# Reading run registers on VectorE: one read per run in the loop in place of three batches of six

**Profile.** How to read it: one execution, slowest core, us unless ns; L and a number is a source line. 1 busy time by engine, 2 the same in 40 slices (tenths; PEclk the granted TensorE clock), 3 DMA queues, 4 the chain that set the end, 5 groups by cost and what they waited for, 6 DMA issues and landing times.

```text
span 216.1 us, 3196 instructions
## 1 busy us (share of the span) xinstructions
PE 174.4 (81%) x1061; PEld 103.0 (48%) x1061; DVE 143.3 (66%) x248; ACT 57.8 (27%) x150; POOL 48.0 (22%) x73
## 2 busy tenths in 40 slices
PE   0199977777777777777888988999999997999993
PEld 0023211111111111111227785587999986999673
DVE  0699888888888888888995888895217342232224
ACT  2000000000000000000005876585245764666430
POOL 7000000000000000000020120006757777575500
PEclk9999999999999999999999999999999999999999
DMA  6999999999999999999993002004799999972153
GB/s 222 358 420 425 423 421 425 421 425 425 425 425 421 423 425 420 423 425 420 405 341 113 0 2 97 3 0 135 236 314 388 400 360 338 367 239 78 36 196 107
DMA packets 13886, 64.42 MB, mean 298 GB/s; under 512 B 2361, under 2 KB 4025, under 8 KB 9129
## 3 DMA queue, kind: packets, MB, share of 16 engines
q1 hardware_dynamic: 11650, 60.93, 71.6%
q0 software_dynamic: 1248, 2.56, 3.5%
q10 hardware_dynamic: 976, 0.79, 1.1%
HBM read 61.71 MB, written 2.56 MB: 297 GB/s over the span
## 4 chain that ended last, share of the span: by engine, by line
PE 43%; DMA 36%; DVE 11%; DVEq 2%; ACT 2%; issue 2%; POOL 1%; SPq 0%; POOLq 0%; ACTq 0%
DMA ring<-tiles_dram 30%; PE psum L918 10%; DVE ring L288 8%; PE psum L1089 7%; PE psum L1021 7%; PE psum L1029 6%; PE psum L1100 6%; DMA rest_tile<-rest_dram 3%; DMA t_rows<-t_dram,src 3%; DVEq L867 2%; PE psum L958 2%; PE psum L952 2%; PE psum L983 1%; DVE rest_tile L288 1%; PE psum L1041 1%
## 5 line engine op out<-in xcount | busy, mean ns | idle before, releaser
L288 DVE TENSOR_TENSOR ring<-ring 128x2048 f32<-128x2048 f32 (+2 forms) x44 | 89.7, 2058 | 13.1 <-DMA ring<-tiles_dram 13.0
L918 PE MATMUL psum<-ring 128*64 128x512 f32 x312 | 77.0, 617 | 23.2 <-DVE ring L288 23.0
L918 PEld LDWEIGHTS psum<-ring 128*64 128x64 f32 x312 | 20.0, 139 | 80.9 <-DVE ring L288 54.5
L550 ACT ACTIVATE g<-psum,w 128x128 f32<-128x128 f32 x92 | 26.3, 368 | 24.0 <-PE psum L1089 24.0
L462 ACT ACTIVATE h_rows<-psum 128x512 f32<-128x512 f32 x1 | 0.6, 597 | 111.4 <-PE psum L918 111.4
L438 POOL DMA_INDIRECT y_dram<-y_rows,dst x23 | 22.7, 989 | 13.5 <-DVE y_rows L842 9.5
L1089 PE MATMUL psum<-tb,w 128*128 128x128 f32 x184 | 24.6, 277 | 0.4 <-DVE tb L835 0.2
L1100 PE MATMUL psum<-w,g 128*128 128x128 f32 x184 | 24.4, 275 | 0.5 <-ACT g L550 0.5
L288 POOL TENSOR_TENSOR ring<-ring 128x512 f32<-128x512 f32 x1 | 1.7, 1721 | 102.9 <-DMA ring<-tiles_dram 102.9
L1089 PEld LDWEIGHTS psum<-tb,w 128*128 128x128 f32 x184 | 22.3, 192 | 1.1 <-issue 0.7
L1100 PEld LDWEIGHTS psum<-w,g 128*128 128x128 f32 x184 | 22.4, 192 | 0.7 <-DVE y_rows L842 0.7
(11 more groups left out here) (154 smaller groups left out, 115.9 us busy)
## 6 DMA issues: line engine op xcount, KB each, us to landing
ring<-tiles_dram SPq DMA_DIRECT2D x37, 1120.0 KB, 11.8
w<-routed_dram SPq DMA_DIRECT2D x23, 578.0 KB, 6.1
sw<-shared_dram SPq DMA_DIRECT2D x2, 512.0 KB, 12.1
ring<-tiles_dram SPq DMA_DIRECT2D x3, 256.0 KB, 10.7
ring<-tiles_dram SPq DMA_DIRECT2D x1, 608.0 KB, 10.7
ring<-tiles_dram SPq DMA_DIRECT2D x1, 512.0 KB, 11.6
t_dram<-h_rows SPq DMA_DIRECT2D x2, 256.0 KB, 2.0
y_dram<-y_rows,dst POOLq DMA_INDIRECT x23, 3.6
```

Of the source, the lines that this page charges most:

```text
L288: return eng.tensor_tensor(w, w, m, ALU.mult)
L550: n = eng.activation(g[:, b % 2, cols], banks[b % 2][:, cols], ACT.Gelu, bias=w[:, b % WRING, B1 + fb:B1 + fb + 1])
L918: return eng.matmul(banks[n // 2][el * B:(el + 1) * B, :], tile[0:parts, P:W0], tile[0:parts, c:c + 512], start=start, stop=stop)
```

**Starting point.**

| What | Value |
|---|---|
| median of 3 (lowest to highest) | 217.84 us (217.16 to 218.1) |
| profiled execution: time / span | 217.9 us / 216.1 us |
| TensorE granted clock, mean | 0.998 |
| busy share: PE, DVE, ACT, POOL | 81%, 66%, 27%, 22% |
| chain that ended last, DVEq L867 | 2% |
| routed stage, first up to last down on TensorE | 153.94 to about 203.4 us |
| gather of block 15: issued, landed (chain) | 177.17, 183.13 us |
| scatters and gathers on POOL from 162.54 to 177.17 us | one each 2.66 us |

**Reference program.**

```
h = einsum('bg,egp->bep', x, weight * mask) + bias      # 64 x 16 tokens of 128, from 5000 inputs
h = h + attention(layernorm(h))
t = layernorm(h).reshape(1024, 128)
shared = sum over 2 shared experts: gelu(t @ sw1.T + sb1) @ sw2.T, + sb2
top_v, top_i = top_k(softmax(t @ gate_w.T + gate_b), 2)  # 2 of 8 routed experts for each token
oe = gelu(t @ rw1.T + rb1) @ rw2.T + rb2                 # of each chosen expert, width 512
out = h + shared + sum(oe * top_v)
```

**Change tried.**

`read_runs(n)` reads the registers of the runs not yet read up to n. Before, five are read ahead of the loop, and six after the copy at b = 0 (ahead of `block_out(0)`), six after `block_out(6)` and six after `block_out(12)`. After, five are read ahead of the loop as well, and then one after `block_out(b)` for b from 0 to 17, that of run b+5. The same 23 values are read, by 19 calls in place of four.

```
-READS = (5, 11, 17, NB)
-READ_TURN = (0, 6, 12)
+READS = 5
...
-            read_runs(READS[0])
+            read_runs(READS)
             destinations()
...
             for b in range(-3, NB):
                 if b + 3 < BLOCKS:
                     t_block_keep(b + 3)
                 if b + 3 < NB:
                     run_copy(b + 3, block_of[b + 3])
-                if b == READ_TURN[0]:
-                    read_runs(READS[1])
                 if b >= 0:
                     block_out(b)
                 if b == 1:
                     pair_weights()
-                if b in READ_TURN[1:]:
-                    read_runs(READS[1 + READ_TURN.index(b)])
+                if 0 <= b < NB - READS:
+                    read_runs(READS + b + 1)
```

**Forecast.** The prediction took TensorE to set the pace in the routed stage. Block 15 landing 1.5 us earlier and 0.3 us from the third batch summed to -1.8 us, giving 216.1 us, range 215.3 to 217.4.

**Effect.** The edit saved 1.0% of the run time.

| | before | after |
|---|---|---|
| median (lowest to highest), us | 217.84 (217.16 to 218.1) | 215.48 (215.33 to 215.54) |
| span of the profiled execution, us | 216.1 | 213.7 |
| ratio of times, 95% interval | | 0.9896 (0.9879 to 0.9914) |

What follows compares the result with a forecast made beforehand.

Steps and rivals of the forecast that it cites:

- The main cause: Routed stage: first batch of reads holds back output 0; GpSimd waits 1.79 us, TensorE stands still 1.53 us for block 15.
- That a read of one register is short: VectorE's register reads: a single read takes about 0.55 us and fits the 0.92 us of idle time.
- Its rival: VectorE loads: 1.2 us or more whatever the length, 1.7 us a read, time near 224 us; slower overall had 0.11.
- its step of 0.24 us: VectorE's register loads: the cost was taken to grow by about 0.24 us for each value.
- block 15, 1.5 us predicted: GpSimd's gather for TensorE: first scatter starts 1.5 us earlier, and block 15 lands 1.5 us earlier.
- The prediction's smaller doubt: GpSimd's gathers, now amid earlier weight loads, might land later; no size given.
- third batch, 0.3 us predicted: Routed stage: the third batch delays a copy and costs TensorE about 0.2 to 0.4 us; 0.3 us in the sum.
- The second batch: Middle of the routed stage: this batch of reads costs TensorE as little as the third, about 0.2 to 0.4 us.
- The prediction's 1.8 us: TensorE's path to the end: 1.5 us from block 15 and 0.3 us from the third batch.

Runs made afterwards that it cites:

- run 11: Not a follow-up kernel: a run inside the routed stage, counted from 0, with one up and one down multiplication on TensorE; no measured kernel time of its own.

**Why the prediction held, and which of its sizes were off.**

- **The main cause.** In the kernel before, six registers were read in one batch ahead of the first run's output. This held the output from about 159.1 to 161.97 us; GpSimd, in order, waited 1.79 us with its first scatter, and every gather behind it was late. TensorE stood still 1.53 us for the rows of the last block, block 15. The prediction said so, and the runs show it: moving that batch alone behind the output took the kernel from 217.81 to 215.98 us, putting it alone back into the changed kernel cost 1.67 us, and gathering one block further ahead with all batches in place gave 216.20 us, though the output stayed late.
- **That a read of one register is short.** The prediction took SyncE's 0.27 us as the price of a load of one value, with about 0.24 us for each further value. Its rival was a fixed 1.2 us a load, with VectorE as the bound and a time near 224 us. The traces show 0.306 us for one value, 1.212 us for four and about 1.42 us for six: a load grows with its values, by no even step, and takes 0.24 to 0.31 us a value on average. A whole read costs VectorE 0.5 us in about 0.9 us that it had idle, so the rival is out. Two of the prediction's numbers were off without weight for the result: its step of 0.24 us counted five values in a load that holds four, while the price of a single read came from SyncE; and the rival's VectorE would by the prediction's own terms need 2.6 to 2.7 us a run, not 2.5. The Trainium skill's page "DMA: Bandwidth & Descriptors", section "Latency and other measured facts", gives `tensor_load` a floor of about 600 ns. These loads of one value, 0.306 us on VectorE and 0.27 us on SyncE, lie below it, and the measurement decides. The Trainium skill's page "Runtime: NRT & Kernel Launch", section "Instruction fetch mechanics", says of the runtime's own register loads that they take some 200 ns a register even in bulk. The loads here are the kernel's own, and took more than that: 0.24 us a value for six, 0.30 us for four, 0.31 us for one.
- **Size missed: block 15, 1.5 us predicted.** The prediction counted only the earlier issue, which came to 1.48 us. The gather also landed faster, after 5.57 us in place of 5.96. Together they make 1.87 us. The prediction's smaller doubt, that gathers issued earlier might land later, had the wrong sign.
- **Size missed: third batch, 0.3 us predicted.** TensorE took 0.45 us longer around this batch of six reads late in the stage than it takes there with single reads: besides the pause itself, the up multiplication that follows a wait takes 0.97 us to the next start in place of 0.89. Putting this batch alone back into the changed kernel cost 0.39 us.
- **The second batch.** The prediction gave the batch in the middle of the stage as little as the third. It delayed TensorE by some 0.5 us (the down multiplication of run 11 at 180.25 us with the batch, 179.78 without, both with the early gather), but TensorE then waits for block 15 anyway, and with the batch the block's turn comes at 181.30 us in place of 181.21.
- **The sum.** 1.48 + 0.39 + 0.45 us, and 0.09 us by which the whole stage came earlier without the change's doing, make 2.41 us; the two spans differ by 2.4 us. The prediction's 1.8 us lacked the second term and part of the third; its 216.1 us lies 0.6 us over the measured 215.48 us.

Open: why the last gather lands faster when it is issued earlier. Over the six kernels its landing took 5.96 us when issued at 177.17 us, 5.81 at 176.93, 5.57 at 175.60, 5.7 at 175.56, 5.53 at 175.50 and 4.4 at 174.44, amid weight loads, with a mean DMA share of 0.94 to 1.02 from issue to landing. No run isolated what it met there.

**What to carry to other kernels.**

Work that no one waits for, put ahead of the one result that another in-order engine does wait for, is paid by every later operation of that engine for as long as it has no idle time to catch up in: ask of a batch what stands behind it in program order, and move the result ahead or the batch behind. Moving the batch by one position gave 1.83 of the 2.36 us; splitting the reads to one per run added the rest, about 0.5 us. When the chain of waits names a hole, look whether the engine behind it was idle there: here it blamed the second batch while GpSimd had been late, and busy, since the first.

**What was not expected of the hardware.**

Over the six kernels the gather of the last block landed after 4.4 us (issued at 174.44 us) to 5.96 us (issued at 177.17 us), the earlier the faster but for one of them, over issues only 2.7 us apart. And a pause of TensorE cost more than its idle time: the group of eight matmuls after the wait for the third batch (189.09 us) took 0.97 us to the next start in place of 0.89 us.
